# x and its matrices in 16-bit halves, and the pooled context's weights spread unnormalised, in a decoder layer

## What was changed

x, transposed, is rounded to f16 by ScalarE (high half), and GpSimd subtracts that half from x for the low half; both matrices are split in the same way during the setup, scaled by 256. Each f32 product becomes three f16 products. The scaled result is undone in the tanh's scale and in apow. For the pooled context, the weights' sum is carried as one more column of the row of exponentials; the row is spread to all partitions unnormalised by a product that stands later in TensorE's step, and VectorE normalises the four columns of the pooled context. The ring of x has two buffers in place of three.

```diff
-        x_sb = a.ring(3, W2)
+        x_sb = a.ring(2, W2)
+        xT16 = a.take(W2).bitcast(F16).rearrange("p (a n) -> p a n", a=2)
...
GpSimd, in each step:
                     norm_pool(pool, mv1, mv1_s, nrm1, ve1_s, rs1_s, mr1_s, nb1_s, x1_s, a)
+                if real(i + 1):
+                    pool.wait_ge(xThi_s, i + 2)
+                    g.tensor_tensor(xT16[:, 1, :], xT_sb[(i + 1) % 2], xT16[:, 0, :], ALU.subtract).then_inc(xTlo_s, 1)
                 if real(e):
                     scatter(e, 1)
...
ScalarE, in the setup and in each step:
+            s_.activation(gm[:, 0, :, 0:D], gw_raw, ACT.Copy, scale=WSCALE).then_inc(gm_s, 1)
...
-                    s_.activation(two(th), gate_ps, ACT.Tanh, scale=0.5).then_inc(th_s, 1)
+                    s_.activation(two(th), gate_ps, ACT.Tanh, scale=0.5 / WSCALE).then_inc(th_s, 1)
+                if real(i + 1):
+                    act.wait_ge(xT_in[(i + 1) % 2], 16 * turn(i + 1, 2) + 16)
+                    wait(act, gate_mm, i + 1)
+                    s_.copy(xT16[:, 0, :], xT_sb[(i + 1) % 2]).then_inc(xThi_s, 1)
...
-                    s_.activation(erow[:, :], vrow_ps, ACT.Exp, bias=nvmax[:, 0:1], scale=1.0,
-                                  accum_out=vsum[:, 0:1]).then_inc(verow_s, 1)
-                    act.wait_ge(vinv_s, b + 1)
-                    s_.activation(vsel, ident[0:2, 0:2].unsqueeze(2).to_broadcast([2, 2, P]), ACT.Copy, scale=vinv[:, 0:1]).then_inc(vsel_s, 1)
+                    s_.activation(erow[:, 0:P], vrow_ps, ACT.Exp, bias=nvmax[:, 0:1], scale=1.0,
+                                  accum_out=erow[:, P:P + 1]).then_inc(verow_s, 1)
...
VectorE, in the setup and in each step:
+            v.scalar_tensor_tensor(out=gm[:, 1, :, 0:D], in0=gw_raw, scalar=WSCALE, in1=gm[:, 0, :, 0:D],
+                                   op0=ALU.mult, op1=ALU.subtract).then_inc(gmlo_s, 1)
...
-                    dve.wait_ge(verow_s, b + 1)
-                    v.reciprocal(vinv[:, :], vsum[:, :]).then_inc(vinv_s, 1)
...
                     dve.wait_ge(pc_mm, b + 1)
+                    v.reciprocal(vinv[:, :], p_ps[:, :, P]).then_inc(vinv_s, 1)
...
+                    v.tensor_tensor(hcn[:, :].rearrange("p (c s) -> p c s", s=2), hc[:, :].rearrange("p (c s) -> p c s", s=2),
+                                    vinv[:, :].unsqueeze(1).to_broadcast([P, DC, 2]), ALU.mult).then_inc(hcn_s, 1)
...
TensorE:
                 if real(a):
-                    pe.wait_ge(xT_in[a % 2], 16 * turn(a, 2) + 16)
+                    pe.wait_ge(xTlo_s, a + 1)
...
-                            last = mm(bp_ps[:, s, :], part(xT_sb[a % 2], ch, s), gm[:, ch, D:2 * D], start=ch == 0, stop=ch == DC - 1)
+                            for k, (pa, pw) in enumerate(PARTS):
+                                last = mm(bp_ps[:, s, :], part(xT16[:, pa, :], ch, s), gm[:, pw, ch, D:2 * D],
+                                          start=ch == 0 and k == 0, stop=ch == DC - 1 and k == 2)
...
-                            last = mm(gate_ps[:, s, :], part(xT_sb[a % 2], ch, s), gm[:, ch, 0:D],
-                                      start=a == 0 and ch == 0, stop=a > 0 and s == 1 and ch == DC - 1)
+                            for k, (pa, pw) in enumerate(PARTS):
+                                last = mm(gate_ps[:, s, :], part(xT16[:, pa, :], ch, s), gm[:, pw, ch, 0:D],
+                                          start=a == 0 and ch == 0 and k == 0, stop=a > 0 and s == 1 and ch == DC - 1 and k == 2)
...
                     last.then_inc(hq_mm, 1)
-                    pe.wait_ge(vsel_s, b + 1)
-                    for s in range(2):
-                        last = mm(p_ps[:, s, :], vsel[:, s, :], erow[:, :], start=True, stop=True)
-                    last.then_inc(pc_mm, 1)
...
                     last.then_inc(x2T_mm, 1)
+                if real(b):
+                    pe.wait_ge(verow_s, b + 1)
+                    for s in range(2):
+                        last = mm(p_ps[:, s, :], ident[0:2, s:s + 1].to_broadcast([2, P]), erow[:, :], start=True, stop=True)
+                    last.then_inc(pc_mm, 1)
                 if a >= 0 and real(a + 1):
```

More of the change, by code:

```diff
@@ L99, in build @@
         sim_ps = bank(5)[:, 0:2 * P].rearrange("p (s n) -> p s n", s=2)
-        p_ps = bank(5)[:, 0:2 * P].rearrange("p (s n) -> p s n", s=2)
+        p_ps = bank(5)[:, 0:2 * P + 2].rearrange("p (s n) -> p s n", s=2)
         aT_ps = bank(6)[:, 0:2 * P]
@@ L125, in build @@
         ones_b = sb("ones_b", [P, P], BF16)
+        scales_b = sb("scales_b", [3, P], BF16)
         iota8 = sb("iota8", [P, E])
@@ L152, in build @@
         scol = sb("scol", [P, 2])
-        vsum = sb("vsum", [2, 1])
-        vinv = sb("vinv", [2, 1])
-        erow = sb("erow", [2, P])
+        erow = sb("erow", [2, P + 1])
+        vinv = sb("vinv", [P, 2])
         hc = sb("hc", [P, 4])
+        hcn = sb("hcn", [P, 4])
         lg = sb("lg", [P, 2, E])
@@ L179, in build @@
         dest = sb("dest", [P, TU, 2], U32)
-        AREA = 22750
+        AREA = 22686
         area = sb("area", [P, AREA])
         a = Arena(area, 0, AREA)
-        x_sb = a.ring(3, W2)
+        x_sb = a.ring(2, W2)
+        xT16 = a.take(W2).bitcast(F16).rearrange("p (a n) -> p a n", a=2)
         xT_sb = a.ring(2, W2)
@@ L188, in build @@
         bpw = a.take(W2)
-        gm = a.take(DC * 512).rearrange("p (c n) -> p c n", c=DC)
+        gm = a.take(DC * 512).bitcast(F16).rearrange("p (a c n) -> p a c n", a=2, c=DC)
         apow = a.take(D)
@@ L199, in build @@
         w1row = a.take(D)
-        vsel = qT[0:2, 0:2 * P].rearrange("p (s n) -> p s n", s=2)
         x1 = a.ring(2, W2)
@@ L215, in build @@
         bias_part = [wx[0:1, 0, k, :].bitcast(BF16) for k in range(2)] + [wx[0:1, 1, 0, :].bitcast(BF16)]
+        gw_raw = x2T[0].bitcast(F32).rearrange("p (c n) -> p c n", c=DC)
         Bw_sb = x1[0][0:S, 0:D]
@@ L242, in build @@
         k1_in, k2_in = sems("k1_in k2_in")
-        x_in = [sem(f"x_in{i}") for i in range(3)]
+        x_in = [sem(f"x_in{i}") for i in range(2)]
         c_in = [sem(f"c_in{i}") for i in range(4)]
@@ L257, in build @@
         out_done = [sem(f"out_done{i}") for i in range(2)]
-        pool_k, exp_s, rw_s, bias_in_s, part_s, rest_s, dk_s, set_mm, apow_s, gm_s, wplus_s, pad_s = sems(
-            "pool_k exp_s rw_s bias_in_s part_s rest_s dk_s set_mm apow_s gm_s wplus_s pad_s")
+        pool_k, exp_s, gmlo_s, xThi_s, xTlo_s, rw_s, bias_in_s, part_s, rest_s, dk_s, set_mm, apow_s, gm_s, wplus_s, pad_s = sems(
+            "pool_k exp_s gmlo_s xThi_s xTlo_s rw_s bias_in_s part_s rest_s dk_s set_mm apow_s gm_s wplus_s pad_s")
         whi_s, wlo_s = sems("whi_s wlo_s")
@@ L270, in build @@
             "bpw_s nsmax_s vcol_s gated_s rinv_s anorm_s bn1_s mv1_s lg_s m8_s i8_s idx_s oh_s ohb_s xmeta_s")
-        nvmax_s, vinv_s, vsel_s, place_s, count_s, pm_s, posf_s, posr_s, bn2_s, mv2_s, x1hq_s, hc_s, wx_s = sems(
-            "nvmax_s vinv_s vsel_s place_s count_s pm_s posf_s posr_s bn2_s mv2_s x1hq_s hc_s wx_s")
+        nvmax_s, vinv_s, hcn_s, place_s, count_s, pm_s, posf_s, posr_s, bn2_s, mv2_s, x1hq_s, hc_s, wx_s = sems(
+            "nvmax_s vinv_s hcn_s place_s count_s pm_s posf_s posr_s bn2_s mv2_s x1hq_s hc_s wx_s")
         addx_s, ve1_s, rs1_s, mr1_s, nb1_s, ve2_s, rs2_s, mr2_s, nb2_s, xlo_s = sems(
@@ L286, in build @@
         K1 = [(decay[:, 0, :], log_decay), (bias_in[:, 0:D], gate_b), (bias_in[:, D:2 * D], b_qv), (ident[:, :], c_ident),
-              (Bw_sb, Bw), (CwT_sb, CwT), (gm[:, :, 0:D], gwT.rearrange("(c p) n -> p c n", p=P))]
+              (Bw_sb, Bw), (CwT_sb, CwT), (gw_raw, gwT.rearrange("(c p) n -> p c n", p=P))]
         K2 = [(tri[:, :], c_tri), (wsim_sb[:, :, :], w_sim), (bsim_sb[:, :], b_sim.partition_broadcast(P)),
@@ L352, in load_x @@
             def load_x(p):
-                load(x_sb[p % 3], x, p).then_inc(x_in[p % 3], 16)
+                load(x_sb[p % 2], x, p).then_inc(x_in[p % 2], 16)
             def load_c(p):
@@ L377, in _ @@
             load_c(1)
-            load_x(2)
             load_c(2)
@@ L399, in _ @@
                 if real(i) and real(i + 2):
-                    sp.wait_ge(gate_mm, i + 1)
+                    sp.wait_ge(xTlo_s, i + 1)
                     load_xT(i + 2)
@@ L407, in _ @@
                     sp.dma_start(x2Td[d], x2T[d % 2]).then_inc(x2T_out[d % 2], 16)
-                if i >= 0 and real(i + 3):
+                if i >= 0 and real(i + 2):
                     sp.wait_ge(addx_s, i + 1)
-                    load_x(i + 3)
+                    load_x(i + 2)
                 for u in range(2 * i + 4, min(2 * i + 6, UNITS)):
@@ L498, in _ @@
             g.memset(ones_b[:, :], 1.0).then_inc(pool_k, 1)
+            g.memset(scales_b[:, :], WSCALE).then_inc(pool_k, 1)
             g.memset(eps[:, :], EPS).then_inc(pool_k, 1)
@@ L502, in _ @@
             g.memset(padrow[:, :, 0:D], 0.0).then_inc(pad_s, 1)
-            pool.wait_ge(pool_k, 4)
+            pool.wait_ge(pool_k, 5)
```

(39 more changed lines are left out.)

## The computation

```python
def _L0_attn_ref(x, B_w, C_w, gate_w, gate_b, log_decay):
    Bu_proj = einsum('bls,ds->bld', einsum('bld,sd->bls', x, B_w), C_w)
    a = broadcast(sigmoid(log_decay))
    h = exclusive_scan(a, Bu_proj)
    return sigmoid(einsum('bld,ed->ble', x, gate_w) + gate_b) * h

def _L0_xattn_ref(encoder_hc, decoder_hq, w_sim, b_sim, W_qv, b_qv):
    Sim = ...
    A = softmax(Sim, axis=2)
    hq_hat = einsum('bij,bjd->bid', A, decoder_hq)
    Batt = softmax(max(Sim, axis=2), axis=1)
    hc_bar = einsum('bi,bid->bd', Batt, encoder_hc)[:, None, :]
    feats = concatenate([encoder_hc, hq_hat, encoder_hc * hq_hat, encoder_hc * hc_bar], -1)
    return feats @ W_qv + b_qv

x = layernorm(x + _L0_attn_ref(x, ...))
x = layernorm(x + _L0_xattn_ref(x, ctx, ...))
x = layernorm(x + _L0_ffn_ref(x, ...))
```

## Baseline

| what | value |
|---|---|
| time before, median of 3 runs | 1391.76 us (1388.1 to 1391.95) |
| the profiled execution's own time | 1389.58 us |
| its span in the trace | 1387.3 us |
| TensorE busy | 1320.8 us (95%) |
| TensorE weight loads busy | 1119.8 us (81%) |
| VectorE busy | 883.0 us (64%) |
| ScalarE busy | 616.8 us (44%) |
| GpSimd busy | 562.9 us (41%) |

### Its profile

The page is one execution under the profiler, slowest core; times in us unless marked ns, Lnnn a source line. Parts: engine busy times, 40 slices in busy tenths (PEclk is TensorE's granted clock), DMA queues, the critical chain, the costliest instruction groups (busy, mean ns, idle before and its releaser), DMA issues.

```text
span 1387.3 us, 32777 instructions
## 1 busy us (share of the span) xinstructions
PE 1320.8 (95%) x10495; PEld 1119.8 (81%) x10496; DVE 883.0 (64%) x2232; ACT 616.8 (44%) x1108; POOL 562.9 (41%) x826
## 2 busy tenths in 40 slices
PE   4999999999999999699999999999999999999996
PEld 2788888878888878588888888888888888888874
DVE  3678888888886766345545545545545546877776
ACT  2566666666665553233333333333333334444433
POOL 1235566666566655032222222222222234444442
PEclk8899999999999999899999999999999999999998
DMA  6345566555554333333322222222222226665652
GB/s 195 107 143 169 184 200 195 177 183 180 164 172 134 100 107 108 87 68 78 70 65 69 64 65 69 63 65 70 63 65 69 64 78 201 183 183 187 175 157 69
DMA packets 201025, 167.99 MB, mean 121 GB/s; under 512 B 113954, under 2 KB 160804, under 8 KB 200932
## 3 DMA queue, kind: packets, MB, share of 16 engines
q1 hardware_dynamic: 178036, 122.80, 32.2%
q0 software_dynamic: 12960, 35.54, 7.4%
q10 hardware_dynamic: 9936, 8.46, 1.8%
HBM read 83.18 MB, written 64.91 MB: 107 GB/s over the span
## 4 chain that ended last, share of the span: by engine, by line
PE 52%; POOL 21%; issue 17%; DVE 5%; ACT 2%; DMA 1%; SPq 1%; ACTq 0%; POOLq 0%; DVEq 0%
PE ps L1068 31%; PE ps L1272 14%; POOL expert_rows L511 8%; POOL nrm L489 3%; POOL area L525 3%; PE ps L1092 2%; POOL area L533 2%; POOL nrm L491 1%; POOL nrm L493 1%; DVE area L800 1%; POOL nrm L486 1%; PE ps L1130 1%; POOL area L555 1%; DVE area L1007 1%; PE ps L1142 1%
## 5 line engine op out<-in xcount | busy, mean ns | idle before, releaser
L1068 PE MATMUL ps<-area,wall 128*128 128x256 f16 x4944 | 561.7, 273 | 19.1 <-DMA area<-expert_rows 10.1
L1068 PEld LDWEIGHTS ps<-area,wall 128*128 (+1 forms) x4944 | 481.2, 98 | 84.2 <-issue 26.5
L998 DVE SCALAR_TENSOR_TENSOR area<-area,ps 128x1024 f32<-128x1024 f32 x71 | 86.7, 1222 | 197.2 <-ACT area L705 190.1
L1272 PE MATMUL ps<-wall,area 128*128 x1704 | 197.8, 273 | 3.4 <-issue 3.4
L1272 PEld LDWEIGHTS ps<-wall,area 128*128 128x128 f16 x1704 | 165.4, 98 | 26.8 <-issue 7.8
L548 POOL DMA_INDIRECT expert_out<-area,dest x142 | 138.8, 977 | 81.7 <-POOL dest L543 50.0
L697 ACT CAST area<-area 128x1024 f16<-128x1024 f32 x71 | 74.2, 1045 | 209.4 <-DVE area L992 209.4
L543 POOL TENSOR_TENSOR dest<-second,area 128x2 uint32<-128x2 uint32 x71 | 14.8, 209 | 361.6 <-ACT area L701 332.6
L511 POOL DMA_INDIRECT expert_rows<-area,posr x128 | 128.3, 1002 | 32.5 <-issue 32.5
L705 ACT ACTIVATE area<-ps 128x1024 f32<-128x1024 f32 x71 | 72.7, 1023 | 150.3 <-PE ps L1068 150.3
L995 DVE TENSOR_TENSOR area<-area 128x1024 f16<-128x1024 f32 x71 | 87.0, 1226 | 80.1 <-ACT area L697 80.1
(11 more groups left out here) (154 smaller groups left out, 2016.9 us busy)
## 6 DMA issues: line engine op xcount, KB each, us to landing
area<-expert_out SPq DMA_DIRECT2D x64, 256.0 KB, 3.9
area<-in_wunits SPq DMA_DIRECT2D x54, 256.0 KB, 3.5
area<-in_xT SPq DMA_DIRECT2D x32, 256.0 KB
area<-in_x SPq DMA_DIRECT2D x32, 256.0 KB, 2.9
area<-in_cT SPq DMA_DIRECT2D x32, 256.0 KB, 3.4
area<-in_ctxt SPq DMA_DIRECT2D x32, 256.0 KB, 3.0
x_rows<-area SPq DMA_DIRECT2D x32, 256.0 KB
x_cols<-area SPq DMA_DIRECT2D x32, 256.0 KB, 3.9
```

Source lines behind the costliest of these rows:

```text
L998: v.scalar_tensor_tensor(out=tthg, in0=tthg, scalar=1.0, in1=g_ps, op0=ALU.add, op1=ALU.mult).then_inc(thg_s, 1)
L1068: last = mm(acc_ps[:, hch * TR:(hch + 1) * TR], wunit(e, w * DC + ch, pw, hch * P, (hch + 1) * P), xT[:, at:at + TR], start=ch == 0 and k ...
L1272: last = mm(ty_ps[:, h, :], thT[c.slot(2)][:, pa, at:at + P], wdown(ec, hch, pw), start=hch == 0 and k == 0, stop=hch == HC - 1 and k == 2)
```

## Timing with the edit

The kernel now needs 0.69% more time.

The changed kernel takes 1399.81 us (median of 4 runs, 1398.65 to 1401.45) beside 1390.61 us for the kernel before (four runs, 1388.1 to 1391.95): the ratio is 1.0069, with a 95% interval from 1.0055 to 1.0084. So the change costs 9.2 us. The two profiled executions differ by 12.3 us in span, 1399.6 against 1387.3; the one of after is the longest of its four runs.

The account below looks back on a forecast made before the run. TensorE looked like the first stage's bound; after the change GpSimd's own cycle would set steps with scatters at 15.5 us. Early steps -4.5, setup 1, 25 scatter steps +14 us: 1402 us predicted, range 1382 to 1414.

Parts of the forecast that it names:

- TensorE's products: First stage, products of x with both matrices: 24 f16 products at 0.114 us take 2.73 us in place of 3.46.
- TensorE's own step: First stage: TensorE gains 0.73 us in a step and would need about 14.2 us.
- GpSimd's subtraction would set the step from the first scatters on: From step 6, GpSimd's cycle with one more subtraction takes 15.5 us; TensorE waits, and 25 steps lose 0.55 us each, +14.
- The step that failed: GpSimd's cycle of 14.93 us: its wait for statistics shrinks from 2.19 to 1.55 us at best, so about 14.25 at least.
- the sum of a step: GpSimd's step with scatters: about 14.25 us plus a subtraction of 1.17 to 1.25 us, nothing hiding it, gives 15.5 us.
- GpSimd's other wait: GpSimd's 1.78 us wait for ScalarE's rounding of x2: plain latency, since ScalarE starts as soon as GpSimd has finished.
- The early steps and the setup: About six early steps without scatters gain 0.73 us each, -4.5; setup's added roundings and first split cost about 1 us.
- The pooled context's part: Its shorter chain and later product relieve VectorE, ScalarE and waits that cost nothing now; no gain counted.
- the sum: Whole kernel: -4.5 for early steps, 1 us for the setup, +14 for steps with scatters; 1402 us predicted.

## Afterwards

### Why the prediction was right, and where it was wrong

The main cause of the measured 9.2 us: in the 21 steps that both scatter rows and split weights, the step grew from 15.00 to 16.00 us, because the halves of x put a subtraction on GpSimd (it makes the chain 1.11 us longer) and a rounding on ScalarE (0.51 us from its start to that of the next operation) into a chain that closes on itself once a step: GpSimd's layernorm of x2, ScalarE's queue, VectorE's splitting of weights and statistics, GpSimd's layernorm of x1, subtraction, scatters. TensorE, which set the step before (busy 314.92 of the 314.92 us of these steps), now waits (316.48 of 335.91). One such step took 15.94 us along this chain; without the two it would take about 14.3 us, an estimate from these numbers and less than TensorE's 15.00.

Three runs show it. With the subtraction moved to VectorE and all else kept the kernel took 1382.5 us, 17.3 less. With the rounding only moved behind the softmax on ScalarE it took 1388.2 us, 11.6 less. And the kernel before, with one subtraction of that size on GpSimd whose result nothing reads, and with the loads of x held until it is done, took 1421.0 us, 31 more. That run shows that one subtraction there is enough to set the step. It does not show its price: ScalarE waited 17.5 us for scatters to land in it, and 2.0 us in the changed kernel.

- TensorE's products: predicted to fall from 3.46 to 2.73 us a step. They take 2.62. This term was right, and it is worth nothing in the steps where TensorE waits for others. TensorE's own step, 14.2 us by the forecast, shows only where the chain is out of the way: with the subtraction in GpSimd's wait and the statistics ahead of the splitting it was busy 14.3 us of a step of 14.69.
- That GpSimd's subtraction would set the step from the first scatters on: right in direction. The step that failed is the bound for it, a cycle of GpSimd's own queue with a wait for statistics that "shrinks at best to the 1.55 us that other steps show": 15.5 us a step and +14 us over 25 steps were forecast, 16.00 and +21.0 over 21 steps came. In the kernel before this wait was 1.58 and 2.19 us in turn in most steps; in the changed kernel it stayed at 2.17 to 2.19 us in every one of these steps, because it was no slack of GpSimd's: ScalarE's new rounding, which the sum of a step left out, and VectorE's splitting stand ahead of the statistics. With the rounding moved behind the softmax it was 1.57 us in most steps, and once the weights were all split 1.15 us, below the bound; the step then fell to 14.67 and 14.92 us in turn with the subtraction in it.
- That GpSimd's other wait, for ScalarE's rounding of x2, is plain latency: not so in the kernel before, where it was 1.78 and 2.65 us in turn and ScalarE shows no wait for GpSimd's layernorm of x2 from 120 to 440 us. In the changed kernel it is 1.78 us in most of these steps, and there ScalarE waits for GpSimd in every one.
- The early steps and the setup: forecast -4.5 and +1 us. Together they gave -6.0 us by the 4th pair. The setup's added work delayed nothing: GpSimd's first addition of x starts at 24.34 us, 1.4 us earlier than before (25.72). The other 4.6 us are the early steps', as forecast.
- The pooled context's part: taken as worth nothing. With this part alone the kernel before took 1382.8 us, 7.2 less, as its product then costs 0.2 us less a step on the engine that sets the step. In the 21 slow steps of the changed kernel it falls where TensorE waits; there it was not measured alone.
- That the sum came out near (1402 against 1399.8 us) was luck, as errors offset each other: +14 - 4.5 + 1 = 10.5 was forecast, +21.0 - 6.0 - 1.2 - 1.5 = 12.3 came in the profiled execution. The loss was 7.0 us larger than forecast, and the gains 5.2 us larger.

TensorE's clock is not the cause, though the granted clock of this stretch is 0.96 in the changed kernel and 1.00, the upper level of 2.4 GHz, before. In one step, after TensorE had waited 1.22 us for ScalarE, its granted clock was 0.54 for 3.2 us, close to the lower level of 1.2 GHz: four passes took 1.66 us and the next four 1.91 us. In the step behind it TensorE did not wait there, the granted clock was 1.00, and the same passes took 1.03 us each four. The two steps took 15.95 and 15.98 us. What stays open is why the pooled context's product is cheaper in its later place, and why the scatters landed too late in the run with the unread subtraction.

The reading with which these experiments began was itself too simple. GpSimd's wait for statistics looked like the place where its subtraction costs nothing; put there, the kernel took 1397.9 us. VectorE's splitting of weights, which runs in that wait, was held up nearly as long as GpSimd's long operations ran: two splittings take 1.28 us with no long operation of GpSimd beside them, 2.39 us beside its addition of x (1.29), and 3.60 us beside addition and subtraction (1.28 + 1.15). The Trainium skill, page "SBUF — State Buffer", section "Who interferes with whom", states that a VectorE instruction with two inputs in SBUF contends with a GpSimd instruction that reads SBUF, and that the pair of ports that they share is an exclusive lock; a VectorE instruction with at most one SBUF input, outside the two-port modes, does not contend. The trace agrees: the splitting has two such inputs and loses 1.11 us beside 1.29 and 2.32 us beside 2.43, the statistics have one and take 0.75 us beside the subtraction. With the statistics ahead of the splitting, so that only they run beside the subtraction, the kernel took 1369.3 us.

The Trainium skill, page "Perfetto Trace Analysis", section "Tensor Engine Instruction (MATMUL, LD_WEIGHTS)", says that ScalarE, VectorE and GpSimd are strict FIFOs. The trace agrees: ScalarE is busy for 44% of the span, and yet one rounding of 0.6 us a step ahead of the softmax, where nobody needed it yet, cost 11.6 us over all steps, by the run that moved it.

### What to carry to other kernels

When the engine that sets a step is made faster, look for the next chain that closes on itself once a step, and follow it across all in-order queues and not down one engine: a wait inside it is slack only if what it waits for is not behind the same chain. New helper work belongs in a queue behind the entries that the chain needs, and a wait of GpSimd in which VectorE works on two SBUF operands is no free place for GpSimd's work. Two entries in the wrong order cost 28.6 us here with the same work on every engine.

### What the runs showed of the hardware

VectorE's splitting of a unit of weights (128x512, two inputs in SBUF) took 0.67 to 0.68 us in every instance of the kernel that runs it behind the statistics, and up to 3.17 us in the one that has two GpSimd operations beside it; the view of that line in the first of these kernels over 105 to 441 us, with counts and shortest, median and longest time in ns:

```profile
L870 DVE SCALAR_TENSOR_TENSOR wall<-area,wall x42: 672/678/682, 110.2 to 404.8; 128x512 f16<-128x512 f32 x42
```

The same view of the kernel with addition and subtraction beside it, over the whole span:

```profile
L866 DVE SCALAR_TENSOR_TENSOR wall<-area,wall x54: 670/1586/3173, 23.8 to 431.7; 128x512 f16<-128x512 f32 x54
```

Also not expected: with the two-row f32 products of the pooled context behind the f16 transposes, and no longer between f32 products and those transposes, TensorE's stretch from the context's products to the bias took 1.98 and 2.18 us in turn, and 2.18 and 2.38 us in nearly every step of the kernel before. The matmuls are the same but for one column.
